# Two accumulator banks in turn for the values of a gated attention loop

## The diff under test

Groups 4 to 7 turn their values through banks 7 and 6 instead of bank 7 alone. VectorE takes their low parts one iteration later than before, and TensorE waits for the low part of the group before that one. To free bank 6, the row totals go to columns 300 and up of the scores' banks 0 and 1, and the floor of the normalizer to columns 400 and up of bank 1, so that the totals are gathered by two copies instead of one. Ahead of the loop the values of groups 0 and 1 are computed behind `queries(1)` instead of between the two halves of the gates' sums, the values of group 2 behind `queries(3)`; their high and low parts move accordingly.

```diff
--- before.py
+++ after.py
@@ vit_tower
-        V_BANKS = (2, 3, 6, 7, 7, 7, 7, 7)
+        SUMS_AT = 300
+        V_BANKS = (6, 7, 5, 6, 7, 6, 7, 6)
@@ TensorE
                 gate_sums(xm_hl, c, 4, first=c == 0)
-            pe.wait_ge(expanded, 1)
-            values(0)
-            values(1)
             for c in range(INNER_C):
                 pe.wait_ge(klo_done, c + 1)
                 mm = gate_sums(k_hl, c, 0, last=c == INNER_C - 1)
...
-            pe.wait_ge(vlo_done, 2)
             queries(1)
             pe.wait_ge(conv_done, 4)
-            values(2)
+            values(0)
+            values(1)
             pe.wait_ge(qlo_done, 1)
             queries(2)
...
             queries(3)
+            values(2)
+            pe.wait_ge(vlo_done, 1)
             values(3)
 
             def scores(g):
                 if g == 0:
                     pe.wait_ge(qlo_done, INNER_C)
-                    pe.wait_ge(vlo_done, 2)
...
             for g in range(G):
+                if g == 0:
+                    pe.wait_ge(gate_act, NEXP)
+                    pe.matmul(bank[1][0:GT, 400:400 + GH], nrow[:, :], ident[0:GH, 0:GH], start=True, stop=True).then_inc(floor_mm, 1)
                 if g + 1 < G:
                     scores(g + 1)
-                if g == 0:
-
-                    pe.wait_ge(gate_act, NEXP)
-                    pe.wait_ge(vlo_done, 3)
-                    pe.matmul(bank[6][0:GT, GH:2 * GH], nrow[:, :], ident[0:GH, 0:GH], start=True, stop=True).then_inc(floor_mm, 1)
...
-                    total = bank[6][:, g * INNER_C + c:g * INNER_C + c + 1]
+
+                    total = bank[g % 2][:, SUMS_AT + g * INNER_C + c:SUMS_AT + g * INNER_C + c + 1]
...
                 if g + 4 < G:
-                    pe.wait_ge(vlo_done, g + 4)
+                    pe.wait_ge(vlo_done, g + 3)
                     values(g + 4)
@@ ScalarE
             a.wait_ge(v_zeroed, 1)
-            values_high(0, 1)
...
             queries_high(1)
-            values_high(2)
+            values_high(0)
...
+            values_high(1)
             queries_high(3)
-            values_high(3)
             a.wait_ge(gate_vec, NROW)
             a.activation(nrow[:, :], nrow[:, :], ACT.Exp, scale=-1.0).then_inc(gate_act, 1)
+            values_high(2, 3)
@@ VectorE
-            values_low(0, 1)
             d.wait_ge(gsum_mm, 1)
...
             queries_low(1)
-            values_low(2)
+            values_low(0)
...
+            values_low(1)
             queries_low(3)
-            values_low(3)
+            values_low(2, 3)
...
                 if g >= 1:
                     aggregate(g - 1)
-                if g + 4 < G:
-                    values_low(g + 4)
+                if 4 <= g + 3 < G:
+                    values_low(g + 3)
             ins = aggregate(G - 1)
             d.wait_ge(floor_mm, 1)
-            d.tensor_copy(floor_t[:, :], bank[6][0:GT, GH:2 * GH])
-            link(d.tensor_copy(csum[:, :], bank[6][0:GT, 0:G * INNER_C]))
+            d.tensor_copy(floor_t[:, :], bank[1][0:GT, 400:400 + GH])
+            of_group = "p (g c) -> p g c"
+            d.tensor_copy(csum.rearrange(of_group, g=G)[:, 1::2, :],
+                          bank[1][0:GT, SUMS_AT:SUMS_AT + GH].rearrange(of_group, g=G)[:, 1::2, :])
+            link(d.tensor_copy(csum.rearrange(of_group, g=G)[:, 0::2, :],
+                               bank[0][0:GT, SUMS_AT:SUMS_AT + GH].rearrange(of_group, g=G)[:, 0::2, :]))
```

## The computation

```python
q = _headwise(xc, w_q)                      # xc: silu of a causal convolution of x_m
k = _headwise(xc, w_k)
v = _headwise(x_m, w_v)
ifg_in = jnp.concatenate([q, k, v], axis=-1)
igp = (ifg_in @ w_ig.T + b_ig).transpose(0, 2, 1)
fgp = (ifg_in @ w_fg.T + b_fg).transpose(0, 2, 1)
log_f = jax.nn.log_sigmoid(fgp)
...
log_D = log_fg_mat + igp[:, :, None, :]     # from sums of log_f, causal
max_log_D = jnp.max(log_D, axis=-1, keepdims=True)
D = jnp.exp(log_D - max_log_D)
C = jnp.einsum('bhsd,bhtd->bhst', qh, kh) / float(np.sqrt(DH)) * D
normalizer = jnp.maximum(jnp.abs(C.sum(-1, keepdims=True)), jnp.exp(-max_log_D))
h = jnp.einsum('bhst,bhtd->bhsd', C / (normalizer + EPS), vh)
hn = (h - h.mean(-1, keepdims=True)) / jnp.sqrt(h.var(-1, keepdims=True) + LN_EPS) * ln_w[None, :, None, :]
```

## The kernel as it stood

| | |
|---|---|
| median of 3 runs | 568.76 us (562.05, 568.76, 570.21) |
| profiled execution: its own time / span | 572.03 us / 570.3 us |
| mean granted TensorE clock | 0.904 |
| PE, DVE, ACT, POOL busy over the span | 91%, 71%, 53%, 15% |
| group loop, first output product to last | 62.89 to 88.7 us |
| expert stage's share of the chain that ended last (lines 786 and 805) | 50% |

### Its profile

The page is one execution under the profiler, slowest core; times in us unless marked ns, Lnnn a source line. Parts: engine busy times, 40 slices in busy tenths (PEclk is TensorE's granted clock), DMA queues, the critical chain, the costliest instruction groups (busy, mean ns, idle before and its releaser), DMA issues.

```text
span 570.3 us, 11775 instructions
## 1 busy us (share of the span) xinstructions
PE 517.8 (91%) x4431; PEld 399.7 (70%) x4431; DVE 406.7 (71%) x880; ACT 304.5 (53%) x600; POOL 83.4 (15%) x102
## 2 busy tenths in 40 slices
PE   6899667998999999999999999999988958999866
PEld 4566666776777777777777777777765757777444
DVE  3696567467778777877877777777775897525875
ACT  3577347545555565566445455444543576632931
POOL 5500804400000000000000000000124792200000
PEclk9899789989999999999999999999996975565967
DMA  8702000105354444535444353534100000000001
GB/s 326 290 2 102 3 1 2 56 0 155 119 195 135 158 147 148 194 107 189 134 159 163 130 195 112 181 137 156 43 1 2 0 2 2 1 1 2 1 1 43
DMA packets 12321, 54.08 MB, mean 95 GB/s; under 512 B 1728, under 2 KB 2496, under 8 KB 11776
## 3 DMA queue, kind: packets, MB, share of 16 engines
q1 hardware_dynamic: 12288, 53.65, 27.0%
HBM read 52.89 MB, written 0.76 MB: 94 GB/s over the span
## 4 chain that ended last, share of the span: by engine, by line
PE 80%; DVE 11%; ACT 5%; issue 2%; DMA 1%; POOL 0%; SPq 0%; DVEq 0%; ACTq 0%
PE bank L786 33%; PE bank L805 17%; PE bank L594 2%; PE bank L877 2%; PE bank L1002 2%; PE bank L894 2%; DVE arena L1864 2%; PE bank L551 2%; PE bank L744 1%; PE bank L931 1%; PE bank L980 1%; PE bank L543 1%; PE bank L573 1%; PE bank L954 1%; PE bank L618 1%
## 5 line engine op out<-in xcount | busy, mean ns | idle before, releaser
L786 PE MATMUL bank<-arena 128*128 128x296 f16 x1560 | 217.2, 289 | 0.0
L786 PEld LDWEIGHTS bank<-arena 128*128 128x128 f16 x1560 | 152.6, 98 | 43.8 <-DVE arena L1632 0.2
L805 PE MATMUL bank<-arena 128*128 128x296 f16 x780 | 119.4, 289 | 3.4 <-DVE arena L1636 3.4
L1684 DVE TENSOR_TENSOR arena<-arena 128x296 f32<-128x296 f32 x128 | 61.5, 481 | 59.8 <-ACT arena L1218 57.3
L1218 ACT ACTIVATE arena<-bank 128x296 f32<-128x296 f32 x130 | 53.6, 412 | 86.3 <-PE bank L786 86.1
L805 PEld LDWEIGHTS bank<-arena 128*128 128x128 f16 x780 | 75.8, 98 | 26.6 <-DVE arena L1636 4.9
L1198 ACT ACTIVATE arena<-stage 128x768 f16<-128x768 f32 x64 | 53.7, 842 | 46.0 <-PE bank L805 46.0
L1632 DVE TENSOR_TENSOR arena<-arena,bank 128x296 f32<-128x296 f32 x130 | 59.9, 462 | 4.7 <-DVE arena L1684 0.4
L1636 DVE TENSOR_TENSOR arena<-arena 128x296 f16<-128x296 f32 x130 | 61.3, 472 | 0.3 <-ACT arena L1225 0.3
L1665 DVE TENSOR_TENSOR arena<-stage,arena 128x768 f16<-128x768 f32 x62 | 58.9, 950 | 0.0
L1225 ACT ACTIVATE arena<-arena 128x296 f16<-128x296 f32 x130 | 57.3, 441 | 2.8 <-DVE arena L1632 2.8
(11 more groups left out here) (298 smaller groups left out, 768.7 us busy)
## 6 DMA issues: line engine op xcount, KB each, us to landing
stage<-w_experts SPq DMA_DIRECT2D x32, 768.0 KB, 5.5
arena<-mask_rows SPq DMA_DIRECT2D x31, 592.0 KB, 4.1
arena<-patches SPq DMA_DIRECT2D x3, 576.0 KB, 5.9
l1w<-l_w SPq DMA_DIRECT2D x1, 1536.0 KB, 15.8
wup<-w_up SPq DMA_DIRECT2D x1, 1024.0 KB, 7.8
wraw<-ffn_w SPq DMA_DIRECT2D x1, 1024.0 KB, 13.2
wup<-ffn_w SPq DMA_DIRECT2D x1, 1024.0 KB, 5.0
arena<-tok_w SPq DMA_DIRECT2D x3, 256.0 KB, 4.9
```

The costliest lines, as they stand in the source:

```text
L786: mm = pe.matmul(dst[:, 0:HT], w[:, slot, w_at], half(x, k, hf), start=n == 0, stop=n == 5)
L805: mm = pe.matmul(bank[2 * hf + m][:, 0:HT], w[:, slot, w_at], x[:, hf, :], start=False, stop=last and i == 2, skip_group_check=True)
L1684: d.tensor_tensor(gated[:, hf, :], sg[:, hf, :], mask_ring[:, j, hf * HT:(hf + 1) * HT], ALU.mult).then_inc(gated_done, 1)
```

## Forecast, written ahead of the run

One bank was taken to close the loop's cycle over ScalarE, VectorE and TensorE, with neither TensorE nor VectorE full. Gains 2.6 + 0.2 + 0.7 - 0.2 = 3.3 us of 568.76 gave 565.5 us, range 558.5 to 569.5.

## Measured

Faster: a run takes 1.4% less time than it did.

The changed kernel takes 562.49 us (median of 20 runs), the kernel before in its own 20 runs 570.23 us. The ratio is 0.9862, 95% interval 0.9818 to 0.9907, so 7.9 us less, with an interval of 5.3 to 10.4 us. One and the same kernel varies between 562 and 575 us here, and its mean granted clock with it: among the runs of the kernel before that stand beside the first experiments, one took 562.09 us at 0.926 and one 575.35 us at 0.899. The five shortest runs lie at 562.04 to 562.47 us before and at 555.02 to 555.80 us after, 7 us apart, which fits the ratio.

What follows compares the result with a forecast made beforehand.

Steps and rivals of the forecast that it cites:

- VectorE waits for ScalarE and TensorE for bank 7, and this closes the cycle: Loop over eight groups: VectorE waits about 1.0 us for ScalarE's rounding, TensorE 1.3 us for bank 7; subtractions 3.83 us apart.
- The first iterations stay as they are, since TensorE's work sets the pace at the low clock: Loop's first iterations: no gain, as the granted clock was 0.57 and PE was busy 5.85 of 6.6 us.
- 3.1 us per turn, 2.6 us for the turns: Loop: VectorE's 2.64 us plus handovers give 3.1 us per iteration, 0.7 us off about four; 2.6 us taken for the loop.
- 0.2 us from a sparing of low clock behind 81 us: After 81 us: a shorter wait spares some of the low clock (0.81), 0.2 us more gain.
- Half of the gates' 1.5 us survives, 0.7 us: Ahead of the loop: gates' chain starts about 1.5 us earlier; rounding and subtracting before the last queries leaves 0.7 us.
- The second copy of the totals: At the loop's end: the second copy adds an estimated 0.1 to 0.2 us.
- The changed rhythm brings a longer stretch at the low clock, 569 to 571 us: Loop or behind it: strongest way to the other side, some 6 us more low clock on TensorE gives 569 to 571 us.

Runs made afterwards that it cites:

- the first experiments: The first of six follow-up kernels, testing single parts of the change in the loop: two banks, low part in old turn, 573.18 us; one bank, later low part, 577.21 us.

## Looking back

### Why the prediction was right in its direction and too small in size

The forecast was 565.5 us, 3.3 us less than before; measured were 562.49 us and a ratio of 0.9862 (0.9818 to 0.9907), 7.9 us less. The range of 558.5 to 569.5 us came from the spread of the runs and holds no gain at all as well, so that the time lies in it says little; the steps below say more. The main cause of the gain is the one forecast: in the kernel before, VectorE stood in front of the subtraction of the new values until ScalarE had rounded them, and TensorE in front of the one bank until they were subtracted, so that every turn of the loop was a closed circle over three engines. With the subtraction a turn later VectorE no longer waits, and the second bank lets TensorE go on meanwhile. It shows in the turn of the loop at full clock, 3.83 us before and 2.69 us after. With the new loop alone and the old order ahead of it the turns were 2.68 us, and the stretch from the gates' sums to the scaling of the outputs was 46.2 us against 51.1 us before.

- **VectorE waits for ScalarE and TensorE for bank 7, and this closes the cycle: right, with a second cycle close behind.** In the trace before, the value products waited for the subtraction, ScalarE's exponential for the decays that TensorE computed behind them, and the next subtraction for ScalarE's rounding, 3.83 us in all. With both banks in turn but the subtraction in its old turn, TensorE computed the values ahead of the subtraction, yet the turn stayed at 3.66 us, with 0.86 us of VectorE's wait: a cycle over VectorE and ScalarE alone, which the prediction did not name, is only 0.17 us shorter. With a single bank and the later subtraction the turn was 6.4 us, a part of it at the low clock, and the kernel took 577.21 us. So each half of the change is of use only with the other.
- **The first iterations stay as they are, since TensorE's work sets the pace at the low clock: wrong, and the largest miss.** The first turn with new values took 6.63 us from one product of scores and decays to the next, and 5.05 us with the new loop alone at the same low clock. Before, the decays were there at 67.77 us, but VectorE waited for the rounded values and subtracted them until 69.4 us, and TensorE then waited 0.77 us for that. With one bank and only the subtraction a turn later this turn was 5.04 us as well. These 1.6 us were not in the forecast at all.
- **3.1 us per turn, 2.6 us for the turns: a term too small.** Turns came down to 2.69 us, 1.14 us each instead of 0.7. I had added about 0.45 us for handovers to VectorE's busy time of 2.64 us per turn, but the wait that remains is 0.2 us, as the statistics of the outputs run while ScalarE rounds the weights. The old turn less the wait seen in it, 3.83 - 1.04 = 2.8 us, would have been nearer. With the new loop alone the three turns behind the first took 8.5 us and not 11.5, 3.0 us less; together with the first turn and 0.4 us in the last turns that makes its 4.9 us.
- **0.2 us from a sparing of low clock behind 81 us: too small, and not certain.** Before, the last turns ran at 0.75 of the clock from 82.4 to 88.7 us; after, the loop's last 8.7 us ran at 0.96. But the kernel before with only a gap filled much later had no low clock at that place either and a loop 1 us shorter (24.5 against 25.5 us), so up to 1 us of the loop's gain can be chance in single traces. Against that trace the full change saves 5.4 us from the sums to the scaling (44.6 against 50.0 us) instead of 6.5.
- **Half of the gates' 1.5 us survives, 0.7 us: somewhat too small.** The first queries' products begin 1.54 us nearer to the start of the sums, and the first scores 1.0 us. With only this part of the change the stretch from the sums to the scaling of the outputs was 1.1 us shorter. The second copy of the totals cost 0.06 us, not 0.1 to 0.2: from the last statistics to the first scaling it is 4.36 us after and 4.30 us before.
- **The rest.** The changed stretch accounts for 6.5 us. The other 1.4 us up to 7.9 us are inside the interval of 5.3 to 10.4 us and lie in stages that the change does not touch: in single traces these stages differ by several us for the same code, as the expert stage did, 296.7 or 299.8 us, with the half clock for 6.8 us, between 5 and 13 us behind its start. The cause of that stretch stays open. With the gap of 0.95 us ahead of these experts filled with products, the kernel with the new loop alone took 566.04 us (569.56 us without) and the kernel before 569.77 us; but the clock had fallen at 126.4 us, just ahead of that gap. The Trainium skill, TensorE: Matmul & The Clock Gate, section on a second failure mode of the clock gate, tells of a kernel whose short but frequent idles between groups of matmuls made the clock swing between its two levels. The trace agrees in so far as the low stretch came right behind two short gaps of 0.59 and 0.56 us; the same gaps did not bring it in the kernel before.
- **The changed rhythm brings a longer stretch at the low clock, 569 to 571 us: this did not happen to the full change.** Its low clock around the loop's start was shorter (0.59 over 3.7 us against 0.57 over 6.6 us). The price was too high as well: 6 us more at the half clock hold back 3 us of work, which makes 568.5 us and not 569 to 571 us, and a stretch of 6.8 us cost the experts 3.1 us. Something like it did happen to the parts: with only the work ahead of the loop changed, 1.1 us were saved in the stretch, 3.1 us lost in the experts, and the kernel took 572.75 us, 2.4 us more than before. That the changed rhythm brought this is not shown.

### What to carry to other kernels

In a loop over several in-order engines, follow the cycle until it meets itself, and ask of each wait whether moving its instruction a turn later takes it off. Then see what that turn's delay needs: here a second bank, which by itself gave next to nothing (3.66 against 3.83 us), and without which the delay cost 2.6 us a turn. A cycle that is cut may hide another: here one only 0.17 us shorter stood behind it. A change of a few microseconds is judged by the stretch it touches in the trace and by the whole time separately, since the clock of TensorE in a later stage can give or take 3 us.

### What the runs showed of the hardware

VectorE's low part of the weights (a subtraction with both inputs in SBUF) took 0.46 us by itself, and up to 1.67 us when a GpSimd tensor_tensor with both inputs in SBUF had started just ahead of it. From the kernel with the new loop alone and the gap filled, line 485 on POOL and line 1564 on DVE:

```profile
69.34 1.43 POOL L485 TENSOR_TENSOR arena<-arena 128x592 f32<-128x592 f32 x1
69.42 1.67 DVE L1564 TENSOR_TENSOR c_hl<-cmat,c_hl 74x296 f16<-74x296 f32 x1
```

and in the kernel with the new loop alone, where VectorE's instruction (line 1563) began 0.02 us ahead of GpSimd's:

```profile
69.16 0.46 DVE L1563 TENSOR_TENSOR c_hl<-cmat,c_hl 74x296 f16<-74x296 f32 x1
69.18 1.75 POOL L485 TENSOR_TENSOR arena<-arena 128x592 f32<-128x592 f32 x1
```

Who starts first is spared: there GpSimd's instruction took 1.75 us instead of 1.43. The turn with the long subtraction took 4.3 us and the other 3.0 us, while a product of VectorE with one input in PSUM kept its 0.45 us (62.73 us, with the new loop alone) beside a GpSimd instruction of the same kind (62.58 to 64.11 us). The Trainium skill, SBUF — State Buffer, section "Who interferes with whom", states that a VectorE instruction with two SBUF inputs contends with a GpSimd instruction that reads SBUF, that one with a single SBUF input, outside the faster two-port modes, does not, and that the later of the two waits; all three agree with these rows.
